# Second layer of a two-layer transformer kernel: another order of exponentials and high-part copies on ScalarE, later second-batch key pieces, and high parts on VectorE by a one-element maximum

### What does this kernel compute?

```python
scores = jnp.einsum('bhqd,bhkd->bhqk', q_full, k_full) * scale
scores = jnp.where(causal[None, None], scores, -jnp.inf)
probs = jax.nn.softmax(scores, axis=-1)
y = jnp.einsum('bhqk,bhkd->bhqd', probs, v)
y = y.transpose(0, 2, 1, 3).reshape(B, T, C)
return y @ W_o.T + b_o
# the same block's feed-forward runs beside it: gelu(x Wg) * (x Wu), times Wd, MLP 2048
```

### What was edited?

In ScalarE's program `exponentials` is split: the copy of the high part becomes a function of its own (`probs_hi`), and for each pair of fills both exponentials are issued first, then the copies. The second cut of b1's keys (`k_second`) moves behind the first four exponentials of b0 and two of their copies. In VectorE's program the third cut of b1's keys (`k_third`) moves behind the first `probs_lo` of b0, and the high part is written by a `tensor_reduce` with maximum over an axis of length one in place of a `tensor_copy`.

```diff
# ScalarE
                 a.activation(exps(n), ring[f % 2][:, :], ACT.Exp, scale=SCALE).then_inc(s_e, 1)
-                if n % 3 != 1:
+
+            def probs_hi(nb, *fills):
+                for f in fills:
+                    n = 12 * nb + f
                     a.wait_ge(s_e, n + 1)
                     if n >= NP:
                         a.wait_ge(s_y, (n - NP) // 3 + 1)
...
+                def probs_rest(nb):
+                    probs_e(nb, 4, 5)
+                    probs_hi(nb, 5)
+                    probs_e(nb, 6, 7)
+                    probs_hi(nb, 6)
+                    probs_e(nb, 8, 9)
+                    probs_hi(nb, 8, 9)
+                    probs_e(nb, 10, 11)
+                    probs_hi(nb, 11)
...
                 gelu(7)
-                k_second(b1)
...
-                probs_e(b0, 0, 1, 2, 3)
+                probs_e(b0, 0, 1)
+                probs_hi(b0, 0)
+                probs_e(b0, 2, 3)
+                probs_hi(b0, 2)
+                k_second(b1)
+                probs_hi(b0, 3)
                 hi(7)
-                probs_e(b0, *range(4, 12))
+                probs_rest(b0)
...
-                probs_e(b1, 0, 1, 2, 3)
+                probs_e(b1, 0, 1)
+                probs_hi(b1, 0)
+                probs_e(b1, 2, 3)
+                probs_hi(b1, 2, 3)
                 hi(13)
-                probs_e(b1, *range(4, 12))
+                probs_rest(b1)
# VectorE
-                v.tensor_copy(ph[:, n % NP, :], exps(n)).then_inc(s_phd, 1)
+                v.tensor_reduce(ph[:, n % NP, :], exps(n).unsqueeze(2), AX.X, ALU.max).then_inc(s_phd, 1)
...
                 k_rest(b1)
-                k_third(b1)
-
                 bias_v(b1)
...
                 probs_lo(b0, 0)
+                k_third(b1)
                 probs_hi(b0, 1)
```

### What did one profiled run look like?

One profiled execution on the slowest core, in us unless ns is written; L12 is line 12 of the kernel. 1 busy time (PEld: TensorE's weight loads), 2 busy tenths in 40 slices (PEclk: granted clock), 3 DMA queues, 4 the chain that ended last, 5 costly groups with the idle time before them and its releaser, 6 DMA issues.

```text
span 710.7 us, 12784 instructions
## 1 busy us (share of the span) xinstructions
PE 666.6 (94%) x4426; PEld 530.7 (75%) x4426; DVE 490.3 (69%) x954; ACT 390.1 (55%) x691; POOL 358.0 (50%) x297
## 2 busy tenths in 40 slices
PE   7999999998979899999999999999999999999996
PEld 4777777887968787677777777777777777776774
DVE  6889876677566667763858595584958386558655
ACT  4654433555446554825755572765475385449173
POOL 3334768866646451652736173545446263326463
PEclk9999999999989999999999999999999999999999
DMA  8566746889854855120034030005202000302100
GB/s 310 179 205 220 273 170 213 288 293 282 281 200 148 309 142 191 40 51 2 1 105 104 2 79 13 1 1 151 59 20 72 2 1 31 90 1 65 27 2 30
DMA packets 66802, 82.72 MB, mean 116 GB/s; under 512 B 7090, under 2 KB 50354, under 8 KB 66738
## 3 DMA queue, kind: packets, MB, share of 16 engines
q1 hardware_dynamic: 63156, 73.39, 32.5%
q0 software_dynamic: 3072, 8.39, 3.6%
q10 hardware_dynamic: 512, 0.13, 0.1%
HBM read 40.34 MB, written 28.84 MB: 97 GB/s over the span
## 4 chain that ended last, share of the span: by engine, by line
PE 61%; DVE 10%; ACT 10%; issue 8%; SPq 4%; DMA 4%; POOL 2%; ACTq 1%; POOLq 0%; DVEq 0%
PE acc L656 5%; PE acc L658 4%; PE acc L657 4%; PE ring L656 3%; PE pm L658 3%; PE pm L656 3%; PE pm L657 3%; PE ring L658 3%; PE ring L657 3%; PE ring L1016 3%; PE pv L656 2%; PE ring L1010 2%; PE pv L658 2%; PE pv L657 2%; PE ring L1043 2%
## 5 line engine op out<-in xcount | busy, mean ns | idle before, releaser
L1617 POOL TENSOR_TENSOR hl<-hf,hh 128x512 fp32r<-128x512 f32 (+1 forms) x76 | 101.9, 1342 | 226.4 <-ACT hh L1297 226.3
L1297 ACT ACTIVATE hh<-hf 128x512 fp32r<-128x512 f32 (+1 forms) x76 | 47.6, 630 | 78.6 <-DVE hf L2172 65.1
L656 PE MATMUL acc<-hh,wh 128*128 128x512 f32 (+1 forms) x168 | 72.0, 428 | 3.0 <-POOL hl L1617 3.0
L2236 DVE TENSOR_REDUCE mx<-ring 128x2 f32<-128x512 f32 (+1 forms) x96 | 61.6, 684 | 8.7 <-PE ring L1016 8.7
L658 PE MATMUL acc<-hl,wh 128*128 128x512 f32 (+1 forms) x168 | 66.6, 396 | 0.0
L657 PE MATMUL acc<-hh,wl 128*128 128x512 f32 (+1 forms) x168 | 66.3, 394 | 0.0
L2172 DVE TENSOR_TENSOR hf<-hf,pv 128x512 f32<-128x512 f32 x64 | 43.6, 681 | 32.1 <-PE pv L658 31.8
L1760 POOL TENSOR_TENSOR pl<-act,ph 128x512 f16<-128x512 f32 x32 | 42.6, 1332 | 32.5 <-ACT ph L1512 29.5
L1489 ACT ACTIVATE hf<-pm 128x512 f32<-128x512 f32 x56 | 33.4, 596 | 43.0 <-PE pm L658 37.2
L656 PE MATMUL pv<-xh,wh 128*128 128x512 f32 x128 | 54.0, 422 | 0.0
L658 PE MATMUL pv<-xl,wh 128*128 128x512 f32 x128 | 51.1, 399 | 0.0
(11 more groups left out here) (299 smaller groups left out, 2032.2 us busy)
## 6 DMA issues: line engine op xcount, KB each, us to landing
w4s<-w4hl SPq DMA_DIRECT2D x16, 512.0 KB, 4.2
ws<-qs SPq DMA_DIRECT2D x12, 512.0 KB, 5.3
qT<-qp SPq DMA_DIRECT2D x96, 64.0 KB, 2.4
kT<-kp SPq DMA_DIRECT2D x96, 64.0 KB, 2.5
xs<-yg SPq DMA_DIRECT2D x2, 2944.0 KB, 13.9
ys<-act SPq DMA_DIRECT2D x22, 256.0 KB, 3.9
stage<-w SPq DMA_DIRECT2D x8, 608.0 KB, 5.3
xh<-xs SPq DMA_DIRECT2D x12, 256.0 KB, 3.7
```

The costliest lines, as they stand in the source:

```text
L656: pe.matmul(o, w_hi, x_hi, start=first, stop=False, skip_group_check=True)
L1297: a.activation(h_parts(n)[0][0:rows, :], hf[0:rows, n % 2, :], ACT.Copy).then_inc(s_hh, 1)
L1617: return pool.tensor_tensor(dst, src, hi.bitcast(F32), ALU.subtract)
L2236: v.tensor_reduce(mx[:, i, h0:h0 + nh], ring[j % 2][:, :].rearrange("p (n k) -> p n k", n=nh), AX.X, ALU.max).then_inc(s_mx, 1)
```

### How fast was the old version?

| what | value |
|---|---|
| median of 3 runs | 711.01 us |
| span of the profiled execution | 710.7 us |
| PE busy | 666.6 us (94%) |
| DVE busy | 490.3 us (69%) |
| ACT busy | 390.1 us (55%) |
| POOL busy | 358.0 us (50%) |
| granted TensorE clock | full (9 of 9 in all slices but the first) |
| DMA, mean over the span | 116 GB/s |

### What was predicted before the run?

The prediction took TensorE, 94% busy, to bound the kernel. Gains of 0.7 us for b0 and 0.4 us for b1 made 1.1 us times four groups, 4.4 us: 711.0 - 4.4 = 706.6 us, between 702.8 and 710.4 us.

### Faster or slower?

New time over old: 0.9927, so faster.

The changed kernel took 705.53 us (median of 4 runs, 704.66 to 705.89) against 710.84 us for the kernel before (4 runs). The ratio is 0.9927, 95% interval 0.9913 to 0.9940: faster by 0.7%.

The account below looks back on a forecast made before the run.

Parts of the forecast that it names:

- nearly all of the 9.3 us of waits for exponentials would go: TensorE's waits in eight probability stages: pairing takes a 0.63 us copy ahead of the second exponential away, over 1 us per batch.
- the reduction would take about 0.68 us: VectorE's high part: about 0.68 us, where the copy's median was 1.38 us beside GpSimd and 0.41 us alone.
- a part would be given back at the chain behind the ninth of a batch's twelve exponentials: Ahead of the last value matmuls: the tenth exponential adds about 0.55 us to the chain, the last high part 0.27 us.
- the subtraction of the ninth fill would meet about 0.5 us less contention: VectorE's subtraction behind the ninth exponential, 1.59 us before, perhaps 0.5 us shorter.
- The sum: Whole kernel: 0.7 us gained for b0 and 0.4 us for b1, times four groups, 4.4 us.
- the ninth exponential 0.8 us earlier in a group's first batch and 0.5 us in its second: ScalarE, head of the chain to the last value matmuls: this exponential comes 0.8 us earlier in b0, 0.5 us in b1.
- the tenth 0.55 us inside the chain: ScalarE's new order places one more exponential, about 0.55 us, in the chain ahead of the last value matmuls.
- the last high part 0.27 us longer: VectorE, in the chain to the last value matmuls: this piece, 0.41 us before, costs 0.27 us more.
- the first batch of a group would win more than the second: Each group: b0 gains 0.7 us, b1 0.4 us; moving the keys' second cut brings b0's first exponential forward.
- The strongest way to the other side: VectorE's subtraction keeps 1.59 us, the chain grows 0.8 us, each b1 loses 0.3 us: 712.2 us; chance of slower 0.12.

### Why was the prediction nearly right in time and only partly in cause?

The cause of the measured gain is one pair of edits that act only together. ScalarE's new order takes 9.3 us of waits off TensorE; VectorE's maximum makes room for it in the chain that decides when the value matmuls can run. TensorE's time in the second layer (from its 1,381st matmul to its last; all that changes lies in it) shows it: from 440.3 us the order alone won 1.3 us (439.1), the maximum alone 0.6 us, both together 4.5 us (435.8), and with the key pieces moved as well still 4.5 us. TensorE's waits for exponentials and ahead of the value matmuls add up to 11.8 us in the kernel before, 10.7 us with the order alone and 7.2 us with the whole change; these differences are the gains within 0.2 us. The timed runs agree: ratios to the kernel before of 0.9993 (interval 0.9973 to 1.0012), 0.9999 (0.9974 to 1.0023) and 0.9942 (0.9910 to 0.9973) for the order, the maximum and both.

- That nearly all of the 9.3 us of waits for exponentials would go, over 1 us in each batch: right. The profile after has none of them. At its peak TensorE was 1.3 us ahead in either batch.
- That the reduction would take about 0.68 us: right, it took 0.67 to 0.69 us in all 32 places. The Trainium skill, "SBUF — State Buffer", section "SBUF: two separate sides", says that GpSimd and a VectorE operation in a 2-port mode, or one with two SBUF inputs while GpSimd reads SBUF, hold a shared pair of ports one at a time. The traces agree: the copy went from 0.41 to 1.39 us in the kernel before and the two-input subtraction from 0.67 to 1.70 us in the changed one beside GpSimd, and the one-input reduction never stretched.
- That a part would be given back at the chain behind the ninth of a batch's twelve exponentials (high part, VectorE's subtraction, `normalize`, the next high part, GpSimd's subtraction, last value matmuls): right in place. Waits of the value matmuls grew from 2.5 to 7.2 us.
- That the subtraction of the ninth fill would meet about 0.5 us less contention: right, 1.59 us became 1.05 us in the batch that was read. But this came from the maximum: it took 1.52 us with the order alone and 0.99 us with the maximum alone.
- The sum: its result is better than its terms. It foresaw 4.4 us and the second layer gained 4.5 us. But the terms that it names (the ninth exponential 0.8 us earlier in a group's first batch and 0.5 us in its second, the tenth 0.55 us inside the chain, the subtraction 0.5 us shorter, the last high part 0.27 us longer) come to 0.5 and 0.2 us and not to the 0.7 and 0.4 us that it states; over four groups that is 2.6 us, or 708.4 us. Counted from the batch's first score matmul, in the second group, the ninth exponential started 0.67 and 0.66 us earlier, the tenth cost 0.34 us in both batches, the subtraction was 0.45 and 0.55 us shorter and the last high part 0.26 us longer: 0.52 and 0.61 us, and the last values began 0.54 and 0.62 us earlier. So the tenth exponential was put too dear, the difference between the two batches was not there, and that 4.4 us came so near is in part luck.
- That the first batch of a group would win more than the second, since the moved key pieces bring it an extra 0.3 us: this step failed. To the feed-forward matmul behind its last values the first batch won 0.54 us and the second 0.62 us (second group). With the key pieces left in their old places the first batch won as much, 0.59 us: a head start at the first bank is waited for again at the values, because the chain's end doesn't depend on it.
- What the prediction missed of the cause: it gave the exponentials' order the gain and the maximum a supporting part. With the copy kept, VectorE's copies took up to 1.4 us and its subtractions about 1.6 us beside GpSimd, the ninth exponential waited 0.45 us for GpSimd, and the subtraction behind it ended 0.99 us later than in the whole change. The second batch came out 0.10 us longer than before (18.41 against 18.31 us). The strongest way to the other side that it named, a subtraction that stays slow and a chain that outgrows the gain in the second batch, is this case: it was real for the order alone, at 0.1 us instead of 0.3 us, while the first batch still won 0.28 us; and the maximum is what averted it.
- Of the 5.3 us between the two medians, 4.5 us are accounted for. The other 0.8 us were not traced; the part of the kernel ahead of the change spread over 5.7 us among the traces of this study.

What limits now is a chain in which two ends lie close together. The last value matmuls start 0.21 us behind GpSimd's last subtraction. But VectorE's next feed-forward product, at the end of its own run of work, ends 0.08 us ahead of the matmul that needs it, and where TensorE does wait for it, it starts 0.05 us behind. So an earlier GpSimd alone could win some 0.03 us in a batch, by estimate from these two numbers; VectorE's run has to become shorter too. Two runs bear this out. Putting the ninth fill's copy back between its exponential and the next brought a wait of 0.57 us back in each batch and changed nothing in the second layer (435.7 us), because VectorE's subtraction of that fill ended at the same time. Moving VectorE's last high part of the batch forward made GpSimd's low part early and cost 4.5 us, because a product of `normalize` then met GpSimd and took 1.24 us instead of 0.41. One way was left untried: that last high part meets no GpSimd instruction in the changed kernel. With the order alone the copy took 0.41 us there in all eight batches, and the maximum takes 0.26 us more, on the chain in every batch. A kernel with the copy in that place alone and the maximum in the others was not run.

### What carries over to other kernels?

When a wait on a bottleneck engine is removed, ask at once where the engine will wait next, and sum both places: here 9.3 us of one wait bought 1.3 us until a second engine's chain was shortened. An engine whose speedup alone is worth nothing (0.6 us here) may be what makes another edit pay, so edits to coupled engines have to be timed together as well as apart. Beside busy GpSimd, choose VectorE instructions by their time in that company: a form that is slower alone (0.67 against 0.41 us) was faster than the copy's 1.38 us beside GpSimd, and the same everywhere.

### What did the runs show of the hardware that was not expected?

A very small VectorE product with two SBUF inputs, 128x128 elements, took 0.40 to 0.41 us in 24 of its 32 places in the changed kernel and 1.04 to 1.05 us in the other eight, beside GpSimd. With the high part moved ahead of it, 16 of the 32 took 1.24 to 1.42 us, eight 0.40 to 0.42 us and eight 0.29 us. All the long ones, in both kernels, ended 0.15 us behind the end of the GpSimd subtraction beside them, whether they had started 0.02, 0.07 or 0.39 us behind its start. What such a product takes is then set by what is left of GpSimd's instruction.

The part ahead of the change, with the same 1,381 matmuls in the same order, took 259.6 to 265.3 us in the traces. TensorE's granted clock goes with it in part. The windows view, kernel before and then after (columns: stretch, its length, busy us of PE, PEld, DVE, ACT and POOL, granted clock, DMA share, GB/s):

```profile
200.00:220.00 20.00, 17.84 (x106) 15.93 (x104) 11.94 (x29) 9.10 (x21) 9.70 (x8) 0.83 0.40 140
240.00:260.00 20.00, 19.17 (x89) 15.43 (x88) 9.63 (x19) 10.91 (x21) 6.22 (x7) 0.91 0.61 204
```

```profile
200.00:220.00 20.00, 18.86 (x122) 17.17 (x123) 13.21 (x31) 8.75 (x21) 9.71 (x8) 0.91 0.51 175
240.00:260.00 20.00, 19.00 (x100) 15.36 (x98) 9.79 (x16) 11.82 (x22) 7.73 (x8) 1.00 0.71 225
```

The granted clock fell to half, from 2.4 to 1.2 GHz, for 6.83 and 3.41 us of those two stretches before and for 3.41 us of the first after (and once more, for 3.41 us, near that run's start); ahead of them, from 180 to 200 us, TensorE was busy for 16.9 and 16.8 us of 20. (The table of the kernel before calls the clock full but in its first slice; its page of the profile has 8 in place of 9 in the twelfth, at about 200 us.) In the run with the moved maximum it never fell in this part, which took 259.8 us, though TensorE was busy for 16.8 us of the same stretch. Over the eight traces, 0 and 3.41 us at the lower level went with 259.8 and 259.6 us, three with 6.83 us with 261.0 to 263.0, two with 10.24 us with 263.8 and 263.9, and 13.65 us with 265.3. So the clock is not all of it: equal times at the lower level leave up to 2.0 us. Whether the lower clock lengthens the part, or whatever keeps TensorE waiting there does both, no run separates. So a difference of a few us between two profiles of this kernel says nothing until the unchanged part has been taken out.
